# State-space stage: products of B by pairs into SBUF, weighing by pairs, one scan per state, sums and gate one step later

## The diff under test

B's products are formed two states at a time, in one instruction of 2 x 512 elements, and written to a new SBUF ring of two pairs instead of in place in PSUM. Each state is still scanned by an instruction of its own, now with both inputs in SBUF. The weighing takes two states in one instruction. The pairs' semaphores count pairs. The sums and the gate stand one pair later, the decays run four ahead instead of three, and the rings for pairs have one element of padding per state.

```diff
-    LEAD = 3
+    LEAD = 4
+    NP = NS // 2
+    SEG = CH + 1
...
+        u = sb("m_u", [P, 2, 2 * SEG])
...
+        dA, hc = slots(KEEP * HW, NDA // 2, 2 * SEG), slots(at_hc, NHC, CH)
+        h, Cb = slots(at_h, NP, 2 * SEG), slots(at_h + NS * SEG, NS, CH)
+
+        def halves(pair):
+            return pair.rearrange("p (s t) -> p s t", t=SEG)[:, :, 0:CH]
...
-        SUM_AT = {4: (0, 1), 6: (2, 3), 7: (4, 5), 8: (6,), 9: (7,), 10: (8,), 11: (9,), 12: (10,), 13: (11,), 14: (12,),
-                  15: (13,)}
-        LATE_SUM_AT = {0: 14, 1: 15}
+        SUM_AT = {6: (0, 1), 7: (2, 3), 8: (4, 5), 9: (6,), 10: (7,), 11: (8,), 12: (9,), 13: (10,), 14: (11,), 15: (12,)}
+        LATE_SUM_AT = {0: 13, 1: 14, 2: 15}
...
-                    after(pe, s.S, NS * g + n, NB)
+                    after(pe, s.U, NP * g + n // 2, NB // 2)
...
-                        if prev and n == 3:
+                        if prev and n == 5:
                             project_out(g - 1, c - 1)
...
+                def weigh(g, j):
+                    after(pool, s.S, NP * g + j)
+                    if j % 2 == 0:
+                        pool.wait_ge(s.C[j // 2], 16 * g + 16)
+                    after(pool, s.sum, NS * g + 2 * j + 1, NHC)
+                    first = 2 * j % NHC
+                    pool.tensor_tensor(hc[:, first:first + 2, :], halves(h[:, j, :]), Cb[:, 2 * j:2 * j + 2, :],
+                                       ALU.mult).then_inc(s.HC, 1)
...
-                        dve.tensor_tensor(pB[:, n % NB, :], dtx[:, c % 2, :], pB[:, n % NB, :], ALU.mult).then_inc(s.U, 1)
+                    def product(j):
+                        after(dve, s.B, NS * g + 2 * j + 1)
+                        if j == 0:
                             after(dve, s.dtx, g)
+                        after(dve, s.S, NP * g + j, 2)
+                        first = 2 * j % NB
+                        dve.tensor_tensor(halves(u[:, j % 2, :]), dtx[:, c % 2:c % 2 + 1, :].to_broadcast([P, 2, CH]),
+                                          pB[:, first:first + 2, :], ALU.mult).then_inc(s.U, 1)
                     product(0)
...
+                    for j in range(NP):
+                        if j + 1 < NP:
+                            product(j + 1)
+                        if prev and j == 2:
+                            gated(*prev[0::2])
+                        after(dve, s.U, NP * g + j)
+                        after(dve, s.dA, NS * g + 2 * j + 1)
+                        after(dve, s.HC, NP * g + j, NP)
+                        for n in range(2):
+                            state = halves(h[:, j, :])[:, n, :]
+                            scanned = dve.tensor_tensor_scan(state, halves(dA[:, j % (NDA // 2), :])[:, n, :],
+                                                             halves(u[:, j % 2, :])[:, n, :],
+                                                             T.zero[:, 0:1] if c == 0 else state[:, CH - 1:CH],
+                                                             ALU.mult, ALU.add)
+                        scanned.then_inc(s.S, 1)
```

More of the change, by code:

```diff
@@ L547, in layer0, with slots @@
                                                    xnc[:].rearrange("p a f -> p (a f)")))
[L548 to L552, removed]
+        u = sb("m_u", [P, 2, 2 * SEG])
+        def slots(first, n, width):
+            return G.ROOM[:, first:first + n * width].rearrange("p (n t) -> p n t", t=width)
+        at_hc = KEEP * HW + NDA * SEG
+        at_h = at_hc + NHC * CH
+        dA, hc = slots(KEEP * HW, NDA // 2, 2 * SEG), slots(at_hc, NHC, CH)
+        h, Cb = slots(at_h, NP, 2 * SEG), slots(at_h + NS * SEG, NS, CH)
+        def halves(pair):
+            return pair.rearrange("p (s t) -> p s t", t=SEG)[:, :, 0:CH]
         pf = [ctx.enter_context(nc.psum_tensor(f"m_pf{i}", [P, CH], F32)) for i in range(2)]
@@ L572, in layer0 @@
         s.dterm, s.y, s.out, s.fin, s.add = (sem(n) for n in ("dterm", "y", "out", "fin", "add"))
-        s.B, s.dA, s.U, s.S, s.HC, s.sum = (sem(n) for n in ("B", "dA", "U", "S", "HC", "sum"))
+        s.B, s.dA, s.U, s.S, s.HC, s.sum = (sem(n) for n in ("B", "dA", "U_pair", "S_pair", "HC_pair", "sum"))
         s.norm, s.xn, s.c_out = sem("norm"), sem("xn"), sem("c_out")
@@ L592, in layer0 @@
         TWO_AHEAD = ("norm", "halo", "centre", "variance", "deviation", "normalise")
-        CONV_AT = {7: 1, 8: 1, 10: 1, 11: 1, 13: 1, 15: 1}
-        SUM_AT = {4: (0, 1), 6: (2, 3), 7: (4, 5), 8: (6,), 9: (7,), 10: (8,), 11: (9,), 12: (10,), 13: (11,), 14: (12,),
-                  15: (13,)}
-        LATE_SUM_AT = {0: 14, 1: 15}
+        CONV_AT = {8: 1, 9: 1, 11: 1, 12: 1, 14: 1, 15: 1}
+        SUM_AT = {6: (0, 1), 7: (2, 3), 8: (4, 5), 9: (6,), 10: (7,), 11: (8,), 12: (9,), 13: (10,), 14: (11,), 15: (12,)}
+        LATE_SUM_AT = {0: 13, 1: 14, 2: 15}
         def front_pe(g, b, c, what):
@@ L723, in front_pool @@
                 after(pool, s.c_out, g)
-                after(pool, s.HC, NS * (g - 1) + 7)
+                after(pool, s.HC, NP * (g - 1) + 3)
                 pool.tensor_tensor(bcs[32:64, par, :], bcf[32:64, par, :], bcs[32:64, par, :].bitcast(F32),
@@ L740, in front_pool @@
                 after(pool, s.xc, g)
-                after(pool, s.U, 16 * g - 16, 1)
+                after(pool, s.U, NP * g - NP, 1)
                 pool.tensor_tensor(dtx[:, par, :], dt[:, par, :], xc[:, par, :], ALU.mult).then_inc(s.dtx, 1)
@@ L812, in spread_C @@
                     for q in range(4):
-                        after(sp, s.HC, NS * g + 4 * q + 3, NS)
+                        after(sp, s.HC, NP * g + 2 * q + 1, NP)
                         sp.dma_start(Cb[:, 4 * q:4 * q + 4, :].rearrange("p n t -> p (n t)"),
@@ L870, in sum_state @@
                 def sum_state(g, n):
-                    after(pe, s.HC, NS * g + n)
+                    after(pe, s.HC, NP * g + n // 2)
                     if n == 0:
@@ L936, in decay @@
                 def decay(g, n, par):
-                    m = NS * g + n
                     if n == 0:
                         after(act, s.dt, g)
-                    after(act, s.S, m, NDA)
-                    act.activation(dA[:, n % NDA, :], dt[:, par, :], ACT.Exp, scale=T.A[:, n:n + 1]).then_inc(s.dA, 1)
+                    after(act, s.S, NP * g + n // 2, NDA // 2)
+                    act.activation(halves(dA[:, n // 2 % (NDA // 2), :])[:, n % 2, :], dt[:, par, :], ACT.Exp,
+                                   scale=T.A[:, n:n + 1]).then_inc(s.dA, 1)
                 def statistics(g, b, c):
@@ L958, in chunk @@
                             decay(g + 1, n + LEAD - NS, 1 - c % 2)
-                        if n == 3:
+                        if n == 4:
                             direct_term(g, c)
-                        if prev and n == 4:
+                        if prev and n == 6:
                             result(*prev)
@@ L988, in chunk @@
                     for n in range(NS):
-                        weigh(g, n)
-                        if prev and n == 6:
+                        if n % 2 == 1:
+                            weigh(g, n // 2)
+                        if prev and n == 8:
                             result(*prev)
@@ L1009, in chunk @@
                     product(0)
[L1010 to L1021, removed]
-                            gated(*prev[0::2])
+                    for j in range(NP):
+                        if j + 1 < NP:
+                            product(j + 1)
+                        if prev and j == 2:
+                            gated(*prev[0::2])
+                        after(dve, s.U, NP * g + j)
[8 more added lines that the diff above has]
+                        scanned.then_inc(s.S, 1)
@@ L1767, in sb @@
             return ctx.enter_context(nc.sbuf_tensor(name, shape, dt))
-        G.X = sb("X", [P, B, HW])
+        G.ROOM = sb("X", [P, B * HW + 32])
+        G.X = G.ROOM[:, 0:B * HW].rearrange("p (b f) -> p b f", b=B)
         G.stats = sb("stats", [P, B, NCH, 6])
```

## The computation

```python
N, DI = 16, 128
...
dt = jax.nn.softplus(dbc[..., :R] @ dt_w + dt_b)
Bm = dbc[..., R:R + N]
Cm = dbc[..., R + N:]
A = -jnp.exp(A_log)
dA = jnp.exp(dt[..., None] * A)
dBx = dt[..., None] * Bm[:, :, None, :] * xc[..., None]
def step(h, inp):
    dA_t, dBx_t, C_t = inp
    h = dA_t * h + dBx_t
    return (h, jnp.einsum('bdn,bn->bd', h, C_t))
...
y = ys.swapaxes(0, 1) + xc * D_ssm
y = y * jax.nn.silu(z)
out = (y @ out_w + out_b).reshape(B, H, W, D)
```

## The kernel as it stood

| what | value |
|---|---|
| median of three runs | 7772.26 us |
| lowest, highest | 7744.32, 7792.69 us |
| the profiled execution's own time | 7779.07 us |
| its span | 7777.2 us |
| DVE busy over the span | 5308.6 us (68%) |
| POOL busy over the span | 4108.0 us (53%) |
| PE busy over the span | 5900.0 us (76%) |
| ACT busy over the span | 3558.5 us (46%) |
| granted PE clock, 1000 to 1600 us | 1.00 |
| PE busy, 1000 to 1600 us | 572.17 us |
| ACT busy, 1000 to 1600 us | 485.85 us |

### One profiled run, no edit

One profiled execution on the slowest core, in us unless ns is written; L12 is line 12 of the kernel. 1 busy time (PEld: TensorE's weight loads), 2 busy tenths in 40 slices (PEclk: granted clock), 3 DMA queues, 4 the chain that ended last, 5 costly groups with the idle time before them and its releaser, 6 DMA issues. The chain is left out here.

```text
span 7777.2 us, 91527 instructions
## 1 busy us (share of the span) xinstructions
PE 5900.0 (76%) x21659; PEld 3319.1 (43%) x21659; DVE 5308.6 (68%) x12779; ACT 3558.5 (46%) x7357; POOL 4108.0 (53%) x3880
## 2 busy tenths in 40 slices
PE   5999999999899999999865566655666556565442
PEld 2444444444388888888532232322223222232211
DVE  6999999999855556666455666656566665665556
ACT  5888888788755111222233333333343433333333
POOL 4999999999800001000045565655556555565663
PEclk9999999999999999999987787877778777787665
DMA  5555444454410001000156666666666756666667
GB/s 190 179 174 176 168 173 170 168 171 166 160 62 3 3 0 45 0 0 0 36 167 190 182 183 195 174 191 186 185 206 172 219 173 187 188 176 185 178 181 265
DMA packets 325623, 1132.63 MB, mean 146 GB/s; under 512 B 58859, under 2 KB 59901, under 8 KB 283300
## 3 DMA queue, kind: packets, MB, share of 16 engines
q0 software_dynamic: 188224, 629.56, 28.1%
q1 hardware_dynamic: 136948, 498.69, 18.0%
HBM read 997.72 MB, written 130.29 MB: 145 GB/s over the span
## 5 line engine op out<-in xcount | busy, mean ns | idle before, releaser
L1276 POOL DMA_INDIRECT d_ring<-corner_table,d_idx_now x2304 | 2209.4, 959 | 1691.7 <-issue 992.3
L1474 PE MATMUL d_ps_s<-small,d_mix 128*128 128x128 f32 x2304 | 476.6, 343 | 1306.2 <-DVE d_mix L1646 812.9
L980 POOL TENSOR_TENSOR X<-X 128x512 f32<-128x512 f32 x1024 | 1288.8, 1275 | 168.9 <-DVE X L1018 152.3
L281 PE MATMUL prop_ps<-prop_parts,prop_w_hi 128*128 128x496 f32 (+2 forms) x4536 | 1144.4, 397 | 0.0
L1646 DVE SCALAR_TENSOR_TENSOR d_acc<-d_ring,d_w_now,d_mix 128x128 f32<-128x128 f32 x2304 | 661.2, 354 | 695.3 <-ACT d_mix L1322 341.1
L1018 DVE TENSOR_TENSOR_SCAN X<-X,m_pB 128x512 f32<-128x512 f32 x896 | 1133.3, 1270 | 0.0
L874 PE MATMUL m_pY<-X,small 128*128 128x512 f32 x2048 | 1040.8, 605 | 89.8 <-POOL X L980 89.6
L1474 PEld LDWEIGHTS d_ps_s<-small,d_mix 128*128 128x128 f32 x2304 | 318.6, 173 | 1833.9 <-issue 989.9
L1322 ACT ACTIVATE d_mix<-d_ring,d_w_now 128x128 f32<-128x128 f32 x2304 | 732.2, 391 | 724.5 <-DMA d_ring<-corner_table,d_idx_now 636.1
L281 PEld LDWEIGHTS prop_ps<-prop_parts,prop_w_hi 128*128 128x128 f32 x4536 | 820.8, 189 | 161.6
L1406 PE MATMUL d_ps_out<-d_samp,d_dcn_w 128*128 128x512 f32 x1152 | 813.6, 798 | 35.0 <-ACT X L1309 25.8
(11 more groups left out here) (232 smaller groups left out, 7860.2 us busy)
## 6 DMA issues: line engine op xcount, KB each, us to landing
X<-c_scratch SPq DMA_DIRECT2D x256, 1024.0 KB, 5.1
corner_table<-d_tT SPq DMA_DIRECT2D x248, 256.0 KB
d_ring<-corner_table,d_idx_now POOLq DMA_INDIRECT x2304
X<-in_x SPq DMA_DIRECT2D x8, 2048.0 KB, 15.2
m_res<-in_x SPq DMA_DIRECT2D x64, 256.0 KB, 4.6
x_scratch<-m_res SPq DMA_DIRECT2D x64, 256.0 KB, 2.1
x_scratch<-X SPq DMA_DIRECT2D x8, 2048.0 KB
b_x<-x_scratch POOLq DMA_DIRECT2D x16, 1024.0 KB, 11.8
```

The lines of the kernel that those rows point to most:

```text
L281: mm = pe.matmul(ps[s][:, :, :, a:b], w_hi[:, d % 2, k * P:(k + 1) * P], parts[s][:, :, :, PAD + a + k - MID:PAD + b + k - MID], start=Fal ...
L980: pool.tensor_tensor(hc[:, n % NHC, :], h[:, n, :], Cb[:, n, :], ALU.mult).then_inc(s.HC, 1)
L1276: pool.indirect_dma_start(out=ring[:, m % RING, :], out_offset=None, in_=flat, in_offset=bass.IndirectOffsetOnAxis(ap=idx_now[:, c % 2, m: ...
L1474: turned = pe.transpose(ps_s[k % 3][:, t, :], R[:, k % 3, t, :], G.ident)
```

## Forecast, written ahead of the run

VectorE was taken to set the pace, GpSimd close behind. Without overlap, 18.9 us of scans plus 28.7 us of GpSimd make 47.6 us a chunk against 31.6, 1024 us more over 64 chunks; forecast 8790 us, range 7680 to 8980 us.

## Measured

New time over old: 1.1056, so slower.

The changed kernel took 8589.73 us (median of ten runs) against 7764.46 us, a ratio of 1.1056 with a 95% interval of 1.1029 to 1.1083: 825 us slower. All of it lies in the first stage. In the profiled executions the last gate of the stage starts at 2119.89 us of the span before and at 2947.73 us after, 828 us later; what follows took 5657 us before and 5631 us after (start us, us; before, then after).

What follows compares the result with a forecast made beforehand.

Steps and rivals of the forecast that it cites:

- The direction and the mechanism: First stage: two-SBUF-input scans and GpSimd's SBUF-reading work exclude each other, products fit beside GpSimd; chance 0.68 slower by over 1%.
- both branches: Scans against GpSimd's weighing: either they exclude each other, 1024 us more, or both read SBUF freely, about 7690 us.
- The size: Per chunk of the first stage: 47.6 us against 31.6 us, 16.0 us x 64 chunks = 1024 us more.
- The scans: VectorE's scans in a chunk, without overlap with GpSimd: 16 x 1.18 = 18.9 us.
- GpSimd: 28.7 us: GpSimd's busy time in a chunk, added whole to the scans; eight weighing starts were also said to fall away.
- The gate: VectorE's gate, waiting for the sums: moving it should recover most of its 1.3 us a chunk.
- The forecast's rival: Engines read SBUF freely, gate's and products' waits vanish, 135 us less some 50 us; about 7690 us; faster by over 1%: 0.17.
- The wait on its own scan: VectorE's product pairs each wait on the scan just ahead: about 0.1 us eight times a chunk.

## Afterwards

### Why the prediction was right, and where its sum was off

**The main cause is that a scan with both inputs in SBUF and a GpSimd tensor instruction take turns.** With that operand alone moved to SBUF in the kernel before, and nothing else of the change, the time went from 7803.15 to 8638.24 us, a ratio of 1.1079 (1.1038 to 1.112), against 1.1056 for the whole change. With half the scans so changed it was 8229.15 us, in one run. With the products put back in PSUM and all else of the change kept it was 7877.65 us. In the trace of the changed kernel no scan between 400 and 1600 us ends less than 1.05 us from the end of a GpSimd instruction. The Trainium skill, page "SBUF — State Buffer", section "SBUF: two separate sides", says that a VectorE instruction with two SBUF inputs and a GpSimd instruction that reads SBUF hold an exclusive lock against each other for a whole instruction. These traces agree that the two take turns; a turn is 1.08 us for a scan and 1.06 to 1.07 us for a GpSimd instruction of 512 elements, some 0.2 us less than either lasts alone.

**The direction and the mechanism were right.** The prediction said that the two engines would most likely exclude each other, and that the products, with one PSUM input, would fit beside GpSimd. They do: a product of 1024 elements takes 1.22 us on average in a stage where scans take up to 3.3 us. That the time lies in the range of 7680 to 8980 us says little, as the range spanned both branches; the forecast of 8790 us was 200 us too high.

**The size was too large.** It forecast 47.6 us a chunk, 16.0 us more than before and 1024 us in all; measured were 44.4 us, 12.8 us more, and 825 us. In the trace after, each scan and GpSimd instruction was given the time since the last end on either engine, at most its own duration. By that, two terms of the sum were mis-sized and one was missing:

- The scans: 16 x 1.18 us = 18.9 us, their pitch before, was taken as the time they shut GpSimd out. They have 18.0 us: 1.08 us each where a scan waits behind a GpSimd instruction, up to 1.28 us where it starts only after it.
- GpSimd: 28.7 us, its busy time before, was kept, although the prediction itself said that eight weighing starts fall away. It has 24.5 us, 4.2 us less: the eight pairs 16.9 us, at 2.11 us each against two single weighings of 1.27 us, and the seven other instructions 7.6 us, as their starts lie beside the scans' turns.
- The remainder: 1.8 us of a chunk are neither's; the sum had none. In about 1.2 us of it VectorE is at a product or the gate. As far as the turns stay as they are, this also bounds what VectorE's waits for B and a slower TensorE can have cost: by my estimate at most 1.8 us x 64 = 115 us of the 825.

**The gate.** That moving it would recover most of its 1.3 us a chunk was right for the wait itself: 49.1 us over 38 chunks before, nothing over 27 chunks after. What the move was worth in time was not measured by itself. With the products in PSUM and all else of the change kept, the product's wait for B went from 17.9 to 82.0 us in 1200 us and the kernel was 0.93% slower (0.72% to 1.15%). The forecast's rival, engines that read SBUF freely and a time of about 7690 us, counted the gate's wait and the products' as gone; without the turns the first fell and the second grew.

**The wait on its own scan.** About 0.1 us eight times a chunk was estimated for the product that needs the scan just ahead of it. The order of the kernel gives six such products a chunk. Where nothing else holds them up they start 0.10 us after the scan's end (1022.96 us after a scan that ends at 1022.86), while the products before started some 0.08 us ahead of it: 0.18 us later six times in place of 0.1 us eight times, so the size was near. That it cost time is not shown: the turns set the pace.

### What to carry to other kernels

Before moving an operand of VectorE from PSUM to SBUF, count the SBUF tensors it then reads and look at what GpSimd does at that time: two busy engines that overlapped fully can become one queue, and the price is the sum of their turns less the time that a round takes now. Look for it in instructions that the diff does not touch, whose mean duration rises on both engines, and in records whose ends alternate; the busy share will not show it. A wait that is moved ahead of an in-order engine's other work can come back as a wait for that work: here TensorE stood 3.9 us a chunk ahead of the projection, and the rows of B behind it came late.

### What the runs showed of the hardware beyond what was expected

- A GpSimd turn of 512 elements is 1.07 us where the instruction alone lasts 1.27 us, and a scan's turn is 1.08 us where it lasts 1.26 to 1.28 us alone: some 0.2 us of each can lie beside the other's turn. The Trainium skill, page "GPSIMD Engine Reference", section "Instruction dispatch", puts the floor of two-input work at about 2.5 cycles an element, by my estimate 1.07 us for 512 elements at 1.2 GHz and 2.13 us for a pair. The turn of 512 elements agrees. Pairs come in two lengths: those that began after the scan had ended took 2.00 or 2.36 us, those that waited behind one 1.79 or 2.14 us. The shorter ones lie below that floor; why there are two was not found.
- TensorE's granted clock went from 1.00 to 0.88 in the stretch from 400 to 1000 us, in a stage where its matmuls had two gaps of some 3.9 us a chunk, behind the gate and behind the weighing; the longest wait for the weighing before was 1.1 us. It was low behind such gaps: TensorE ran no matmul from 1024.3 to 1028.1 us; from 1028.2 to 1034.1 us the granted clock was 0.51, which is the lower level of 1.2 GHz, and from 1034.2 to 1040.0 us it was 1.00 again. The time this added was not measured by itself.
- Whether a GpSimd instruction that only writes SBUF would also take turns stays open: a variant that fills the weighed ring with zeros in place of the weighing gave no time.
